# Operand layouts of the attention products: q and k as position pairs, v in long rows

**Trace summary.** How to read it: one execution, slowest core, us unless ns; L and a number is a source line. 1 busy time by engine, 2 the same in 40 slices (tenths; PEclk the granted TensorE clock), 3 DMA queues, 4 the chain that set the end, 5 groups by cost and what they waited for, 6 DMA issues and landing times.

```text
span 16423.6 us, 177667 instructions
## 1 busy us (share of the span) xinstructions
PE 14428.6 (88%) x68104; PEld 9216.9 (56%) x68104; DVE 11028.5 (67%) x18683; ACT 5597.6 (34%) x8880; POOL 2687.1 (16%) x1901
## 2 busy tenths in 40 slices
PE   8988899888998899988999888998889988899888
PEld 3566535665356654576545665456644576445764
DVE  8545976459764597645976459774587745877458
ACT  3333333333333333333333333333333333333333
POOL 0011400114001140011400114001230012300123
PEclk9989998899988999889998899998999989999899
DMA  2356513565125651266522655226552265521665
GB/s 73 77 148 182 138 46 75 153 176 138 48 73 163 167 138 50 70 168 165 134 53 67 178 156 133 55 67 176 160 132 54 65 182 158 130 53 65 182 161 127
DMA packets 1042977, 1943.86 MB, mean 118 GB/s; under 512 B 49187, under 2 KB 796067, under 8 KB 1041957
## 3 DMA queue, kind: packets, MB, share of 16 engines
q1 hardware_dynamic: 891556, 1192.72, 29.3%
q0 software_dynamic: 150528, 739.33, 16.0%
HBM read 1392.88 MB, written 503.32 MB: 115 GB/s over the span
## 4 chain that ended last, share of the span: by engine, by line
PE 62%; DMA 15%; DVE 14%; issue 6%; ACT 1%; SPq 1%; POOL 1%; POOLq 1%; DVEq 0%; ACTq 0%
PE bank L1231 18%; PE bank L1356 10%; DMA arena<-x_normed,idxr 10%; PE bank L1254 7%; PE bank L1306 5%; DVE arena L1144 5%; PE bank L1276 5%; DVE arena L1132 5%; PE bank L1263 4%; DMA arena<-x_normed 2%; PE bank L1403 2%; PE bank L1336 2%; DMA arena<-in_x 1%; DVE arena L1158 1%; PE bank L1215 1%
## 5 line engine op out<-in xcount | busy, mean ns | idle before, releaser
L1403 PE MATMUL bank<-arena,cst 128*128 128x380 f32 (+1 forms) x9120 | 3293.6, 506 | 571.1 <-DVE arena L1144 568.0
L938 DVE SCALAR_TENSOR_TENSOR arena<-arena,dwt 128x512 f32<-128x512 f32 x5376 | 3594.1, 747 | 0.0
L1231 PE MATMUL bank<-arena,diag 128*128 128x512 f32 x6912 | 3061.0, 597 | 0.0
L834 ACT ACTIVATE arena<-arena 128x1520 f32<-128x1520 f32 (+2 forms) x1152 | 1670.8, 1452 | 3159.3 <-DVE arena L1132 2833.7
L1403 PEld LDWEIGHTS bank<-arena,cst 128*128 128x128 f32 x9120 | 1746.5, 197 | 1716.7 <-DVE arena L1144 716.8
L1356 PE MATMUL bank<-arena 126*120 126x216 f32 x9728 | 1914.7, 358 | 579.3 <-ACT arena L808 303.4
L1132 DVE SCALAR_TENSOR_TENSOR arena<-arena,small 128x1520 f32<-128x1520 f32 (+2 forms) x1152 | 2001.0, 1775 | 592.3 <-DMA arena<-x_normed,idxr 366.7
L1231 PEld LDWEIGHTS bank<-arena,diag 128*128 128x128 f32 x6912 | 1277.1, 189 | 1777.8 <-issue 1771.3
L1356 PEld LDWEIGHTS bank<-arena 126*120 126x120 f32 x9728 | 1837.4, 190 | 627.9 <-issue 588.6
L647 POOL DMA_INDIRECT arena<-x_normed,idxr x896 | 1605.5, 1792 | 2497.8 <-DVE arena L1132 2368.8
L1144 DVE SCALAR_TENSOR_TENSOR arena<-arena 128x1520 bf16<-128x1520 f32 (+2 forms) x1152 | 1932.7, 1713 | 14.6 <-ACT arena L834 12.1
(11 more groups left out here) (170 smaller groups left out, 12093.0 us busy)
## 6 DMA issues: line engine op xcount, KB each, us to landing
arena<-x_normed SPq DMA_DIRECT2D x384, 756.0 KB
arena<-x_rows SPq DMA_DIRECT2D x160, 768.0 KB, 6.0
v_pieces<-arena SPq DMA_DIRECT2D x128, 768.0 KB, 3.3
arena<-v_pieces SPq DMA_DIRECT2D x192, 512.0 KB, 16.7
arena<-in_x SPq DMA_DIRECT2D x128, 768.0 KB, 6.0
x_rows<-arena SPq DMA_DIRECT2D x128, 768.0 KB, 4.3
x_rows<-arena POOLq DMA_DIRECT2D x32, 3072.0 KB, 15.7
arena<-in_x POOLq DMA_DIRECT2D x32, 3072.0 KB, 14.2
```

Of the source, the lines that this page charges most:

```text
L834: nc.scalar.activation(rows(zz[at_ % 4])[:, r0:r1, kj:kj + WM], rows(yy[c % 2])[:, r0:r1, kj:kj + WM], ACT.Copy, bias=MAGIC if k % 2 == 0 ...
L938: ins = nc.vector.scalar_tensor_tensor(a, tap(t, j), dwt[:, t, j:j + 1], a, ALU.mult, ALU.add)
L1231: last = mm(bank[6 + q % 2][:, :], diag[:, t - 6, j, :], pre[:, t, j // 3:j // 3 + 4, j % 3:j % 3 + 128], start=(j == 0), stop=(j == 8))
L1403: last = mm(dst, wgt, rows(src)[:, a:z, kj:kj + WM], start=False, stop=False, skip_group_check=True)
```

**Old kernel.**

| what | value |
|---|---|
| median of 3 runs | 16400.78 us (16394.83 to 16419.06) |
| the profiled execution | 16425.3 us, its span 16423.6 us |
| PE busy | 14428.6 us (88%) |
| DVE busy | 11028.5 us (67%) |
| ACT busy | 5597.6 us (34%) |
| POOL busy | 2687.1 us (16%) |
| `L1276`, q by k, in the chain that ended last | 5% of the span |
| `L1306`, v by attention, in the same chain | 5% |
| `L1231`, filters on TensorE, in the same chain | 18% |

**Task.**

```python
qkv = einsum('bhwc,cd->bhwd', x, qkv_w)
qkv = conv_general_dilated(qkv, dw_w, padding='SAME', feature_group_count=3*c)  # 3 x 3, each channel alone
q, k, v = split(qkv, 3, axis=-1)
q = q.reshape(b, heads, c_head, hw)      # 4 heads, 48, 16384: a plain reshape of (h, w, c)
k = k.reshape(b, heads, c_head, hw)
v = v.reshape(b, heads, c_head, hw)
q = _l2_normalize(q); k = _l2_normalize(k)
attn = softmax(einsum('bncs,bnds->bncd', q, k) * temperature)
out = einsum('bncd,bnds->bncs', attn, v).reshape(b, h, w, c)
x = x + einsum('bhwc,cd->bhwd', out, proj_w)
```

**Patch.** q and k are kept as (position pair, channel, 2), so that the 96 values that one product reads lie side by side. VectorE's last multiply-add now ends in the accumulator (four of them instead of three), and ScalarE turns each tile from there into `qb` or `kb` with four copies; the squares read the new layout. v is stored in 8 transfers a step instead of one, in rows by channel, and loaded in 4 transfers of 32 KB rows instead of 12 of 512-byte pieces. In the mix VectorE turns v, four columns of positions at a time, into six buffers `vt`, and the products read those; the results go round four PSUM banks instead of two. The five products into bank 2, whose result nothing used, are gone.

```diff
-                            sp.dma_start(vd[:, 1536 * (m - 1):1536 * m], vst[0]).then_inc(S["v_stored"], 16)
+                            for s in range(2):
+                                for r in range(2):
+                                    c = CH * s + 6 * (m - 1) + 3 * r
+                                    for a in range(2):
+                                        o = 768 * r + 384 * a
+                                        sp.dma_start(vd[c:c + 3, :].rearrange("j (e a w) -> a e j w", a=2, w=128)[a],
+                                                     vst[0][64 * s:64 * s + 64, o:o + 384].rearrange("e (j w) -> e j w", w=128)
+                                                     ).then_inc(S["v_stored"], 16)
...
-                            for j in range(3):
-                                for a in range(2):
-
-                                    src = vd[64 * s:64 * s + 64, :].rearrange("e (r a j w) -> j a r e w", a=2, j=3, w=128)
-                                    sp.dma_start(vb[64 * s + j:64 * s + CH:3, :, a, :], src[j, a]).then_inc(S["v_loaded"], 16)
-                    sp.wait_ge(S["conv_done"], 48 * (hp + 1))
+                            for z in range(2):
+                                sp.dma_start(arena[64 * s:64 * s + CH, VB + 8192 * z:VB + 8192 * (z + 1)],
+                                             vd[CH * s:CH * (s + 1), 8192 * z:8192 * (z + 1)]).then_inc(S["v_loaded"], 16)
+                    sp.wait_ge(S["turned"], 48 * (hp + 1))
...
+                    def turn(n, t):
+                        act.wait_ge(S["conv_done"], 48 * hp + 6 * (n - 1) + t + 1)
...
+                        for cl in range(3):
+                            g0, rho = (256 * cl - t % 3 + 2) // 3, (t - cl) % 3
+                            n_ = 86 if rho == 0 else 84
+                            u0 = (0, 43, 85)[rho]
+                            nc.scalar.activation(by_pair[:, c0 + cl:c0 + cl + 4:3, u0:u0 + n_ // 2, :],
+                                                 src[:, :, g0:g0 + n_].rearrange("p x (u b) -> p x u b", b=2), ACT.Copy)
...
+                        nc.scalar.activation(arena[:, at0:at0 + 12].rearrange("p (x y) -> p x y", x=2)[:, :, 0:ob_ - oa + 1:ob_ - oa],
+                                             src[:, :, ga:gb + 1:gb - ga], ACT.Copy).then_inc(S["turned"], 1)
...
-                                nc.scalar.activation(junk, buf[:, c * SEG:(c + 1) * SEG], ACT.Square,
+                                nc.scalar.activation(junk.rearrange("p (u b) -> p u b", b=2),
+                                                     buf.rearrange("p (u c b) -> p c u b", c=CH, b=2)[:, c, :, :], ACT.Square,
...
+                            if n > 1 and t in (0, 2, 4):
+                                turn(n - 1, t)
+                                turn(n - 1, t + 1)
...
-                                        nc.vector.scalar_tensor_tensor(dst, tap(t, 8), dwt[:, t, 8:9], a, ALU.mult, ALU.add).then_inc(S["conv_done"], 1)
+                                        nc.vector.scalar_tensor_tensor(a, tap(t, 8), dwt[:, t, 8:9], a, ALU.mult, ALU.add).then_inc(S["conv_done"], 1)
...
+                    dve.wait_ge(S["v_loaded"], 64 * (hp + 1))
+                    for g in range(32):
+                        if g >= 6:
+                            dve.wait_ge(S["mixed"], 32 * hp + g - 5)
+                        nc.vector.tensor_copy(vt[g % 6][0:KR, :, :, :],
+                                              vbf[0:KR, :, 4 * g:4 * g + 4].rearrange("p m (i b) -> p i m b", b=2)).then_inc(S["v_turned"], 1)
...
-                    qv = qb.rearrange("p (c u) -> p u c", u=SEG // 2)
-                    kv = kb.rearrange("p (c u) -> p u c", u=SEG // 2)
+                    qv = qb.rearrange("p (u c) -> p u c", c=2 * CH)
+                    kv = kb.rearrange("p (u c) -> p u c", c=2 * CH)
...
-                    for i in range(5):
-                        mm(bank[2][:, :], c_("ident"), w_lo[:, 0:512], start=True, stop=True)
...
-                        if g >= 2:
-                            pe.wait_ge(S["mix_out"], 32 * hp + g - 1)
+                        if g >= 4:
+                            pe.wait_ge(S["mix_out"], 32 * hp + g - 3)
+                        pe.wait_ge(S["v_turned"], 32 * hp + g + 1)
                         for i in range(4):
-                            last = mm(bank[g % 2][:, 96 * i:96 * i + 96], vbf[0:KR, 4 * g + i, :], at[0:KR, :], start=True, stop=True)
+                            last = mm(bank[g % 4][:, 96 * i:96 * i + 96], vt[g % 6][0:KR, i // 2, :, i % 2], at[0:KR, :], start=True, stop=True)
```

More of the change, by code:

```diff
@@ L132, in motif_kernel @@
     xnd = nc.dram_tensor("x1_normed", [PAD + IMG + PAD], F32, kind="Internal").ap()
-    vd = nc.dram_tensor("v_pieces", [128, CH * SEG], F32, kind="Internal").ap()
+    vd = nc.dram_tensor("v_rows", [2 * CH, 16384], F32, kind="Internal").ap()
     xf = x.rearrange("b y w c -> b (y w c)")
@@ L219, in motif_kernel @@
         o0 += 1536
-        acc = [arena[:, o0 + 512 * i:o0 + 512 * (i + 1)] for i in range(3)]
-        o0 += 3 * 512
+        acc = [arena[:, o0 + 512 * i:o0 + 512 * (i + 1)] for i in range(4)]
+        o0 += 4 * 512
         assert o0 <= ARENA, o0
@@ L239, in motif_kernel @@
         VB = 2 * NQ
-        vb = arena[:, VB:VB + 16384].rearrange("p (e a w) -> p e a w", e=64, a=2)
-        vbf = arena[:, VB:VB + 16384].rearrange("p (m w) -> p w m", w=128)
+        KR = 64 + CH
+        vbf = arena[:, VB:VB + 16384].rearrange("p (m w) -> p m w", w=128)
+        vt = [arena[:, 15360 + 512 * i:15360 + 512 * (i + 1)].rearrange("p (i m b) -> p i m b", i=2, b=2) for i in range(6)]
         ob = arena[:, 0:12288].rearrange("p (c w) -> p c w", w=128)
@@ L312, in motif_kernel @@
                  "halo_done own_halo conv_done squared v_stored raw_done raw_taken norm_done nrm_ready root_ready lg_ready "
-                 "exp_ready ablk_ready at_done v_loaded v_copied xr_loaded0 xr_loaded1 mixed mix_out projected "
+                 "exp_ready ablk_ready at_done v_loaded v_turned v_copied xr_loaded0 xr_loaded1 mixed mix_out projected "
                  "x1_ready x1_stored0 x1_stored1 fk_loaded0 fk_loaded1 fk_padded fs_ready r_done r_out g_done "
@@ L317, in motif_kernel @@
                  "hb_loaded0 hb_loaded1 hb_loaded2 hb_loaded3 idx_ready crow_ready y_ready z_ready g_ready summed "
-                 "taken out_stored0 out_stored1 cnt_loaded pe_conv "
+                 "turned taken out_stored0 out_stored1 cnt_loaded pe_conv "
                  "sels_loaded dve_chain act_chain border_done").split()
@@ L342, in end_image, with acc_of @@
             eng.drain()
+        def acc_of(tile):
+            return acc[2 * (tile // 2 % 2) + tile % 2]
         def y_at(n, p):
@@ L435, in _ @@
                             sp.wait_ge(S["v_copied"], 3 * (8 * hp + m))
-                            sp.dma_start(vd[:, 1536 * (m - 1):1536 * m], vst[0]).then_inc(S["v_stored"], 16)
-                    sp.wait_ge(S["v_stored"], 128 * (hp + 1))
+                            for s in range(2):
[6 more added lines that the diff above has]
+                                                     ).then_inc(S["v_stored"], 16)
+                    sp.wait_ge(S["v_stored"], 1024 * (hp + 1))
                     def load_v():
                         for s in range(2):
-                            for j in range(3):
-                                for a in range(2):
-                                    src = vd[64 * s:64 * s + 64, :].rearrange("e (r a j w) -> j a r e w", a=2, j=3, w=128)
-                                    sp.dma_start(vb[64 * s + j:64 * s + CH:3, :, a, :], src[j, a]).then_inc(S["v_loaded"], 16)
-                    sp.wait_ge(S["conv_done"], 48 * (hp + 1))
+                            for z in range(2):
+                                sp.dma_start(arena[64 * s:64 * s + CH, VB + 8192 * z:VB + 8192 * (z + 1)],
+                                             vd[CH * s:CH * (s + 1), 8192 * z:8192 * (z + 1)]).then_inc(S["v_loaded"], 16)
+                    sp.wait_ge(S["turned"], 48 * (hp + 1))
                     load_v()
@@ L691, in take_transposed @@
                                                  bias=gnp[:, 2 + c:3 + c]).then_inc(S["xt_ready"], 1)
+                    def turn(n, t):
+                        act.wait_ge(S["conv_done"], 48 * hp + 6 * (n - 1) + t + 1)
+                        buf, c0 = (qb, kb)[t // 3], 6 * (n - 1)
+                        src = acc_of(6 * (n - 1) + t).rearrange("p (x g) -> p x g", x=2)
+                        by_pair = buf.rearrange("p (u c b) -> p c u b", c=CH, b=2)
+                        single = []
+                        for cl in range(3):
[4 more added lines that the diff above has]
+                                                 src[:, :, g0:g0 + n_].rearrange("p x (u b) -> p x u b", b=2), ACT.Copy)
+                            if rho:
+                                single.append((g0 + 84, 2 * (c0 + cl) + rho - 1))
```

(50 more changed lines are left out.)

**Outcome.** The kernel needs nearly the same time, 0.14% less.

The changed kernel takes 16392.35 us (median of 19 runs, 16349.0 to 16406.9), the kernel before 16412.76 us (median of 19 runs, 16394.83 to 16446.55). The ratio is 0.9986 with a 95% interval of 0.998 to 0.9992: faster by 0.14%, against 4.4% forecast. The time lies 712 us above the forecast (15680) and outside the upper end of its range (16040).

What follows compares the result with a forecast made beforehand. TensorE was taken as the bound: 118.3 us a half becomes 28 + 6.5 + 36 = 70.5, 48 us less, 765 us in all; with 40 us allowed for ScalarE's copies, 15680 us, 8 in 10 between 15450 and 16040.

Steps and rivals of the forecast that it cites:

- The strided reading of q by k is the cost: In q by k: side-by-side operands should cut its 512 records from 106 ns to 55 ns each, 28 us a half.
- v needs about 30 us in long rows: Load of v, 6.3 MB a half: about 30 us in long rows, within the 34 us of q by k and softmax.
- The denser products should raise the clock as soon as the projection does: In the mix: 256 records take 35 us at full clock, 36 with a slow start; at half clock, some 330 us lost.
- The softmax chain gains 1.5 us as it no longer waits behind the five products: Softmax between q by k and the mix: without the five products it falls from about 8 us to 6.5 us.
- the slow start: Start of the mix with nothing keeping TensorE busy ahead of it: 36 us instead of 35 us at full clock.
- ScalarE's turning costs 0.3 us a step, perhaps 7 us: Filter steps: copies of six tiles add 0.3 us a step, 40 us over 128; exposed whole, 7 us, near 16530 us.
- VectorE's copies in the mix hide: In the mix: copies of some 0.55 us a group of four products hide behind TensorE's 1.1 us.

**Why the prediction was wrong.**

The main cause of the measured outcome is that the time saved in reading q and k was spent again before the half ended, in two places. First, the load of v takes 49 us in long rows too, where 30 us were forecast, so TensorE waited 19.8 us a half for it. Second, the mix (the product of v and the attention matrix) stayed at half clock, 54.9 us after 56.3 us before and against 36 us forecast, since nothing kept TensorE warm ahead of it. One half took 115.0 us from the last filter to the projection where the forecast had 70.5 us. The difference is 19.8 us of waiting, 18.9 us of mix, 5.7 us of q by k and 0.1 us of softmax; times 16 it is 712 us, about the distance between 15680 us and the measured 16392.35 us (the forecast also held 40 us for ScalarE that were not needed, so some 40 us stay unexplained).

With half of v left out (the mix then works on old values, with the same amount of work) the changed kernel took 16099.15 us. With half of v left out and the five removed products put back it took 15699.02 us. So each of the two causes is shown by a run that took it away. That the last time is close to the forecast of 15680 us is partly luck: q by k took 33.7 us instead of 28 us and the mix 30.4 us instead of 36 us, two errors that cancel, and that kernel loads only half of v. No run joined the faster load, which brings all of v, with the five products.

- **"The strided reading of q by k is the cost": right.** The 512 records took 54.2 us and take 24.7 us. The estimate was 28 us. A gap of 8.95 us came on top, which I had not counted; the whole took 33.7 us.
- **"v needs about 30 us in long rows": wrong.** This step failed: it mis-sized the term that took the time out of the range. I took the 126 GB/s of the kernel before for a price of 512-byte pieces, and no row stood behind the 30 us. Rows of 32 KB came at 128 GB/s, 6.3 MB in 49.1 us. I also gave the load the whole of q by k and softmax to hide in, though it starts 10.3 us after the last filter, behind the last store of v. With the same rows 4 KB further apart the time was 16407.01 us, no better. With transfers that each reach all 128 partitions, in rows of 16 KB, the load took 21.56 us for a third more bytes, and the kernel 15959.87 us. So the limit lay in how the transfers were cut. That the reach over the partitions is what counts is the likely reading, but not shown by itself, as that run also halved the rows and made the transfers larger; the 12 transfers of the kernel before wrote 16 partitions each and came at the same rate as four of 48. The page "SBUF — State Buffer" of the Trainium skill, in "Door 1: The DMA port swizzle", says that partitions 0 to 63 reach 8 of 16 ports and all 128 reach 16, with 196 and 328 GB/s measured for 1 MiB. This case agrees in direction, with 128 and 389 GB/s; the step is larger here. Of what the 128 GB/s consist beyond that, no run here shows.
- **"The denser products should raise the clock as soon as the projection does": wrong.** This is the other step that failed. The mix starts at a granted clock of 0.50 (1.2 GHz) and stays there for 54.9 us with TensorE busy all the time, in all 16 halves. It is the clock that makes it slow: with 128 moving columns instead of 96 the clock went to 1.00 (2.4 GHz) within some 5 us, the mix took 32.9 us and the kernel 15977.36 us. And the cold start matters: with 22 added products that kept TensorE busy while it waited for v, the mix of 96 columns held 1.00 to its end in 12 of 16 halves, 30.3 us each, and the kernel took 16064.83 us. In the other four halves these products ended 1.5 to 2.9 us too early, and the mix took 53.5 to 54.9 us. The page "TensorE: Matmul & The Clock Gate" of the Trainium skill, in "What's actually happening", says that the throttled state is the default and activity releases it. The trace agrees for the mix with 128 columns and for the projection; for the mix with 96 columns it does not, as 54.9 us of unbroken work released nothing. The prediction had named this outcome and priced it at some 330 us, near 16010 us, which is inside its range; the wait for v came on top.
- **"The softmax chain gains 1.5 us as it no longer waits behind the five products": right in size, wrong in sign for the whole.** It went from 7.9 us to 6.6 us. But those products had brought TensorE warm to the mix, as the rows below show. In the kernel before that was worth nothing, since a record of its mix took 220 ns at either clock. With operands side by side they are worth 24.5 us a half (54.9 against 30.4 us of mix, with half of v left out), and the same change took them out. My sum priced the slow start at 1 us.
- **"ScalarE's turning costs 0.3 us a step, perhaps 7 us": it cost nothing.** The copies took 6.9 us a step, as estimated, but a filter step took 39.2 us before and takes 39.2 us now; ScalarE is 20.8 us busy in it.
- **"VectorE's copies in the mix hide": right.** A copy takes 456 ns, a group of four products 1.7 us cold and 0.94 us warm.

The kernel before, at the end of its softmax and in its mix (window, PE busy (records), PEclk, DMA share, GB/s); the five products run from 2505.8 to 2511.6, the mix starts at 2512.35:

```profile
2504.40:2508.80 4.40, 3.87 (x22) 0.61 0.00 0
2508.80:2512.30 3.50, 3.17 (x9) 1.00 0.00 0
2512.30:2516.00 3.70, 3.65 (x17) 0.94 0.62 201
2516.00:2520.00 4.00, 4.00 (x20) 0.50 0.59 212
```

The forecast gave 0.91 to faster by over 0.2% and 0.02 to a time within 0.2%. The measured 0.14% faster is the outcome that had 0.02; only the sign came out, and the size was 20 us instead of 720.

**What to carry to other kernels.**

When a stage gets faster, ask what else must be there at its end: here the load of v had been as long as the products it hid behind. Products that nothing uses may be the ones that set the clock for the stage behind them; before taking them out, look at the granted clock there, and try the stage with the clock held up. A fixed number of added products is a fragile way to do it: where they ended before v came, the clock was lost again. A load that runs at the same rate with short and with long rows is not limited by its rows: cut it another way, over all 128 partitions first, and measure.

**What the runs showed of the hardware.**

- The clock of this stream of products depended on how it started. The same 256 records ran 54.9 us at 0.50 after an idle stretch and 30.1 to 30.4 us at 1.00 behind dense products. A record of the mix, with 112 partitions, 128 columns of weights and 96 moving, takes 214 ns at the lower level and 115 to 119 ns at the upper.
- Operands 512 bytes apart cost the mix next to nothing at the lower level (220 ns a record, against 214 ns side by side), and everything at the upper: 220 ns at 1.00 too, against 118 ns. In all 16 halves of the kernel before, the mix of such operands began at 1.00 and fell to 0.50 within 2.3 to 4.4 us.
- A load of 6.3 MB into twice 48 partitions ran at 128 GB/s, with 512-byte pieces and with 32 KB rows alike; one of 8.4 MB into 128 partitions, in rows of 16 KB, ran at 389 GB/s.
- TensorE stopped for 3.8 to 9.7 us after 390 or 445 records of q by k, in every half of the changed kernel, whose load of v was slow; with the fast load it did not. The page "Runtime: NRT & Kernel Launch" of the Trainium skill, in "Instruction fetch mechanics", says that a sequencer fetches its instructions through a DMA queue of its own. The trace agrees: in all 16 halves TensorE went on 1.5 to 1.9 us after a 16 KB packet of the instruction queue had ended, and with the fast load the third of these packets ended 14.7 to 17.4 us after the start of q by k instead of 19.0 to 27.4 us. That the fetch was held up behind the load fits all of this, but no run changed the fetch alone.
